# A four-layer graph network on one core: order of two loads, one addition for the marks, and two blocks of inverse norms read in place

**Profile.** The page is one execution under the profiler, slowest core; times in us unless marked ns, Lnnn a source line. Parts: engine busy times, 40 slices in busy tenths (PEclk is TensorE's granted clock), DMA queues, the critical chain, the costliest instruction groups (busy, mean ns, idle before and its releaser), DMA issues.

```text
span 1999.1 us, 32178 instructions
## 1 busy us (share of the span) xinstructions
PE 1316.2 (66%) x8485; PEld 861.0 (43%) x8485; DVE 1460.5 (73%) x3624; ACT 681.2 (34%) x1335; POOL 845.9 (42%) x909
## 2 busy tenths in 40 slices
PE   4899972045556555553586766349998776777677
PEld 3566651034445444442464444245555771111111
DVE  5899992278888888876578788582226425999998
ACT  3666610000000000001467777230001105766776
POOL 0000004267767777730146665300001007777755
PEclk9899995555555555555799899659997797888899
DMA  4899921032221112232213222300000213222211
GB/s 129 288 318 331 322 48 46 8 86 50 49 47 48 50 50 50 50 35 81 65 33 69 47 58 40 108 1 1 1 1 0 93 4 18 40 44 53 45 46 41
DMA packets 127400, 144.54 MB, mean 72 GB/s; under 512 B 25106, under 2 KB 110387, under 8 KB 126905
## 3 DMA queue, kind: packets, MB, share of 16 engines
q1 hardware_dynamic: 101472, 93.08, 15.8%
q0 software_dynamic: 25824, 50.18, 12.0%
HBM read 125.52 MB, written 17.66 MB: 72 GB/s over the span
## 4 chain that ended last, share of the span: by engine, by line
PE 32%; DVE 23%; issue 19%; DMA 8%; POOL 8%; DVEq 8%; ACT 1%; SPq 1%; ACTq 0%; POOLq 0%
PE ps L977 9%; PE ps L572 9%; PE ps L1032 4%; POOL arena L653 3%; DVE arena L1764 3%; PE ps L1128 3%; DVEq L1427 3%; PE ps L992 3%; DVE arena L1810 3%; DMA arena<-unit_rows,arena 2%; DVE arena L1770 2%; DVE ps L1419 2%; POOL sorted_lists L610 2%; POOL small L717 1%; POOL attended_rows L685 1%
## 5 line engine op out<-in xcount | busy, mean ns | idle before, releaser
L1032 PE MATMUL ps<-ident_bf,arena 128*128 128x128 bf16 x2272 | 268.0, 312 | 251.1 <-DVE small L1419 217.0
L1032 PEld LDWEIGHTS ps<-ident_bf,arena 128*128 128x128 bf16 x2272 | 230.8, 146 | 288.5 <-DVE small L1419 253.9
L632 POOL DMA_INDIRECT arena<-v_table,index_now x320 | 306.5, 958 | 103.9 <-issue 64.9
L1153 PE MATMUL ps<-arena 128*65 128x512 f32 x384 | 210.4, 676 | 47.4 <-DVE arena L1770 47.2
L708 POOL DMA_INDIRECT arena<-head_rows,arena x144 | 178.0, 1236 | 131.0 <-DVE arena L1759 80.5
L977 PE MATMUL ps<-arena,adj 128*128 128x385 bf16 x1024 | 211.3, 329 | 9.8 <-DVEq L1210 9.8
L653 POOL DMA_INDIRECT arena<-unit_rows,arena x144 | 138.8, 964 | 127.0 <-DVE arena L1573 49.8
L1251 DVE MAX8 arena<-ps 128x8 f32<-128x512 f32 x256 | 176.5, 690 | 8.9 <-PE ps L992 6.1
L1419 DVE CUSTOM_DVE_ANT_0 ps<-arena,ps,small 128x2048 f32<-128x2048 f32 x71 | 167.2, 2354 | 17.1 <-issue 13.2
L572 PE MATMUL ps<-arena,adj 128*128 128x384 bf16 x1024 | 170.0, 328 | 6.8 <-DVEq L1673 6.8
L1419 DVE CUSTOM_DVE_ANT_0 ps<-arena,ps 128x2048 f32<-128x2048 f32 x71 | 163.0, 2296 | 14.9 <-PE ps L1032 8.4
(11 more groups left out here) (267 smaller groups left out, 2239.9 us busy)
## 6 DMA issues: line engine op xcount, KB each, us to landing
arena<-adj_t SPq DMA_DIRECT2D x128, 512.0 KB, 5.3
arena<-v_table,index_now POOLq DMA_INDIRECT x320, 2.6
x_rows<-arena SPq DMA_DIRECT2D x2, 2048.0 KB, 11.4
arena<-unit_rows,arena POOLq DMA_INDIRECT x144
arena<-head_rows,arena POOLq DMA_INDIRECT x144
head_rows<-arena SPq DMA_DIRECT2D x1, 2112.0 KB, 6.7
unit_rows<-arena SPq DMA_DIRECT2D x1, 2096.0 KB, 7.1
v_table<-arena POOLq DMA_DIRECT2D x32, 64.0 KB, 4.6
```

The source lines that it names most:

```text
L632: pool.indirect_dma_start(gathered[:, s % SLOTS, :], None, table, bass.IndirectOffsetOnAxis(index_now[:, s:s + 1].bitcast(U32), 0)).then_i ...
L1032: ins = nc.tensor.matmul(ps[:, 4 * half + t // 4, (t % 4) * P:(t % 4 + 1) * P], column[:, tt:tt + 1].to_broadcast([P, P]), ident_bf[:], st ...
L1153: ins = nc.tensor.matmul(ps[0:FH + 1, 4 + b * 2 + h, :], cp[:, t, h, :], work3[w][:, h, :], start=(t == 0), stop=(t == T - 1))
```

**Timings so far.**

| what | us |
|---|---|
| median of three runs | 2001.67 |
| the profiled execution | 2000.77 |
| its span | 1999.1 |
| last store of a pooled row issued (L637) | 879.8 |
| dense rows done, `pooled` counted up (L1458) | 895.5 |
| VectorE, one operation on 128x512 f32 (L1466) / on 128x1024 f32 (L1764, mean) | 0.69 / 1.21 |
| busy VectorE, 896 to 926 | 14.87 of 30 |
| store of the inverse norms issued (L393) | 980.4 |
| last product for the units done (L1506) | 981.8 |
| landing of the store of the inverse norms ends VectorE's wait; clearing starts (L1513) | 982.8 |
| first product of the cosine steps (L1520) | 990.3 |
| last fetch of an own row issued (L653) | 1023.7 |

**Task.**

```python
h = jnp.maximum(_layernorm(x), 0.0)
out = jnp.maximum(adj @ (h @ weight) + bias, 0.0)
x = x + max_over_neighbours(out, adj)           # layer 0: graph pooling

h = jnp.maximum(_layernorm(x), 0.0)             # layer 1: cosine attention
norm2 = jnp.linalg.norm(h, axis=1, keepdims=True)
cos = beta[0] * (h @ h.T) / (norm2 @ norm2.T + 1e-07)
P = softmax(cos + (1.0 - adj) * -1e9, axis=1)
x = x + P @ h
# layer 2: normalized adjacency and a linear layer; layer 3: two attention heads
```

**Modification.** On SyncE's queue the reload of `pooled` now stands before the load of the first 16 partitions of x and before the wait for the dense rows. VectorE adds the marks to all of `xr` in one operation once x is loaded; in the loop one addition over four tiles takes the place of four fused ones. The first two blocks of inverse norms are read where they lie in `inv_bc`, once all of it is written and its row stored; only the third is loaded.

```diff
@@ SyncE
             sp.dma_start(xr[LIST_END:P], x_rows[LIST_END:P]).then_inc(sem("xr_in"), 16)
+            sp.wait_ge(sem("pool_put"), 16 * T)
+            sp.dma_start(pooled, pool_dram.rearrange("(i q) f -> q i f", q=P)).then_inc(sem("pooled_in"), 16)
             sp.wait_ge(sem("pooled"), 1)
             sp.dma_start(xr[0:LIST_END], x_rows[0:LIST_END]).then_inc(sem("xr_in"), 16)
-            sp.wait_ge(sem("pool_put"), 16 * T)
-            sp.dma_start(pooled, pool_dram.rearrange("(i q) f -> q i f", q=P)).then_inc(sem("pooled_in"), 16)
...
-            for j in range(BLOCKS):
-                if j >= 2:
-                    sp.wait_ge(sem("den1"), (j - 1) * T)
-                if j:
-                    sp.wait_ge(sem("inv_in"), j * 16)
+            for j in range(2, BLOCKS):
+                sp.wait_ge(sem("den1"), (j - 1) * T)
+                if j > 2:
+                    sp.wait_ge(sem("inv_in"), (j - 2) * 16)
                 inverse(j, j % 2)
@@ ScalarE
                 if g % T == 0:
-                    act.wait_ge(sem("inv_in"), g // T * 16 + 16)
+                    if g // T < 2:
+                        act.wait_ge(sem("inv_bc"), 2 + J)
+                        act.wait_ge(sem("inv_out"), 16)
+                    else:
+                        act.wait_ge(sem("inv_in"), (g // T - 1) * 16)
                 spread_norms(g, g % T, g % 4, g // T % 2)
...
-                    act.wait_ge(sem("inv_in"), j * 16 + 16)
+                    act.wait_ge(sem("inv_in"), j * 16 - 16)
@@ VectorE
             dve.wait_ge(sem("xr_in"), 32)
+            c.up(nc.vector.tensor_tensor(xr, xr, none.unsqueeze(2).to_broadcast([P, T, F]), ALU.add))
+            c.wait(dve)
             dve.wait_ge(sem("pooled_in"), 16)
...
                     nc.vector.tensor_tensor(four, four, ps[:, u, :], ALU.max).then_inc(sem("x0"), 1)
                     dve.wait_ge(sem("x0"), g2 * 2 + u + 3)
-                    for k in range(4):
-                        i = g2 * 8 + u * 4 + k
-                        ins = nc.vector.scalar_tensor_tensor(tile(xr, i), tile(pooled, i), col(none, i),
-                                                             tile(xr, i), ALU.add, ALU.add)
-                    ins.then_inc(sem("x0_sum"), 1)
+                    to = xr[:, bass.ds(g2 * 8 + u * 4, 4), :].rearrange("p k f -> p (k f)")
+                    nc.vector.tensor_tensor(to, to, four, ALU.add).then_inc(sem("x0_sum"), 1)
```

**Effect.** The edit saved 0.67% of the run time.

The changed kernel took 1988.83 us (median of six runs, 1986.63 to 1989.43) against 2001.49 us for the kernel before (six runs beside them). The ratio is 0.9933, with a 95% interval of 0.992 to 0.9946: faster by 0.7%, some 13 us. The profiled execution took 1986.63 us, with a span of 1984.9 us.

What follows compares the result with a forecast made beforehand. Where the change acts, one chain sets the time and its engines take turns. Gains of 3, 3.5 and 5 us (most of the last staying) sum to 11 to 12 us, giving 1990.5 us, range 1986.5 to 1994.5 us.

Steps and rivals of the forecast that it cites:

- The reload lands before the dense rows are done: Pooling stage: the pooled rows' reload is issued near 882 us and has landed before the dense rows finish at 895.5 us.
- What is left in front of the first maximum: Pooling stage: small load (4.3 us alone) and marks' addition (4.3 us) remain; first maximum near 905.7 us, a gain of 3 us.
- The loop gains 3.5 us: Pooling loop: one 128x512 addition replaces four small ones; a pass falls from 2.12 to near 1.65 us, PE's transposes still fitting.
- The norms in place gain 5 us: Cosine layer: inverse norms ready about 982.5 us; VectorE's clearing ends last at 985.3 us, against 990.3 us for the first product.
- The own rows just precede the scaling: Cosine layer: own rows, last fetched at 1023.7 us, land about 3 us later, just before their scaling moved to near 1027 us.
- Nothing later is touched: Behind the scaling of the own rows: the change affects nothing, so the summed gain of 11 to 12 us stands.
- The way to the other side: Small load and marks use up the early reload, loop waits for PE, own rows and slower TensorE clock take the rest: 2002 us.

**Why the prediction was right.**

The forecast was 1990.5 us (1986.5 to 1994.5) and the kernel took 1988.83 us, from 2001.49 us. The main cause of the gain is that two reloads from DRAM no longer stand on the path. At the pooling stage the pooled rows are reloaded while VectorE still works on the dense rows; at the cosine layer the inverse norms are read where they already lie. Three things show it. VectorE's idle time of 13.2 us for the reload fell to a wait of 4.38 us for a small load, and ScalarE's wait of 7.9 us for the norms fell to 0.62 us. In a kernel with only the norms read in place, the first product of the cosine steps came 59.2 us after the statistics of the sum (VectorE's first operation behind the pooling loop), against 64.6 us before (59.5 with the whole change). And with the marks left in the loop, so that only the order of the loads was changed at the pooling stage, the statistics started 23.0 us after the dense rows were done, against 30.3 us before (22.8 with the whole change).

The medians agree with this division by layers: with only the norms read in place the kernel was 4.3 us faster than the kernel before, with only the two parts of the pooling stage 8.5 us (1995.7 to 1991.35 and to 1987.22 us). That makes 12.8 us, against 12.7 us for the whole change, and 11.2 us when it was measured again. The share of the norms is the less certain one: up to the scaling of the own rows the traces give 5.9 us for it in the whole change and 6.35 us alone, the medians 4.3 us (2.2 to 6.0 by the interval).

Point by point:

- **The reload lands before the dense rows are done: right.** It was issued at 881.2 us (forecast 882) and had landed at 891.1 us, 3.4 us before they were done.
- **What is left in front of the first maximum is the small load (an estimate of 4.3 us) and the marks (4.3 us): right.** They took 4.3 us from issue to landing and 4.43 us. The first maximum was forecast 10.2 us after the dense rows, which left 1.6 us for the step from the end of the marks to it, with PE's transposes; that step took 1.9 us, and the maximum came after 10.8. So this term was 2.5 us and not 3. The change leaves a wait on the path here: PE's first transposes read only the dense result, but they wait for a count (`x0`, L1466) that VectorE gives behind the marks (in its row 13.55 us of idle time end at 903.67 us, when the marks are added). Whether giving it earlier saves part of the 1.9 us was not run.
- **The loop gains 3.5 us: too small.** A pass took 1.50 us (12.03 over 8), not the estimated 1.65. The estimate left 0.27 us a pass beside the two operations of 0.69 us, nearly as before the change (2.12 less 0.69 and 1.18 us is 0.25); measured were 0.12 us. Idle times of 0.28 to 0.36 us stood before every second pass before, and of 0.04 to 0.11 us after. The forecast was also worked out short: eight passes of 1.65 us would gain 3.8 us. The loop gained 4.9 us. This is the term that was most off.
- **What the sum hid is that the two pooling parts overlap.** Read as stretches of the two traces, the early reload brings 2.5 us and the shorter loop 4.9 us. Undone one at a time, they are worth 2.7 us (the reload behind the small load again) and only 0.2 us (the marks in the loop again, no more than the same stage differs between traces), and undone together 7.5 us. With the reload issued only behind the small load, the addition of the marks (4.43 us) is hidden behind the reload and the shorter loop is pure gain, 30.3 to 25.5 us. With the early reload the addition stands on the path and eats what the loop gives. So of the 7.5 us, the order of the loads gives 7.3 by itself, and nearly nothing is left for the marks.
- **The norms in place gain 5 us: right.** The first product came 5.1 us earlier against the statistics, and VectorE's clearing ended last, as forecast.
- **The own rows just precede the scaling: wrong in the detail, with small effect.** The prediction moved the scaling by 5 us only, near 1027 us, just behind the last own row (1023.7 and about 3 us). But the steps in front of it became 2.8 us shorter as well, because TensorE's clock was no longer low while they ran. Before, TensorE idled 5.56 us between its first dot products and the first weighing, and from there on its clock was 0.50, the level of 1.2 GHz, for six microseconds. After, it was 0.56 from 976 to 979 us, before the first weighing, and 1.00, the level of 2.4 GHz, from 979 us on, when the weighings began.

The kernel before, its clock by stretches of 3 us (PE, PEld, DVE, ACT, POOL, then granted clock):

```profile
992.00:995.00 3.00, 2.26 (x9) 2.22 (x10) 2.96 (x5) 2.67 (x5) 2.27 (x3) 0.50 0.33 91
995.00:998.00 3.00, 3.00 (x10) 2.04 (x9) 1.52 (x3) 1.26 (x2) 2.21 (x3) 0.50 0.22 50
998.00:1001.00 3.00, 3.00 (x14) 2.04 (x13) 1.29 (x2) 2.09 (x4) 2.39 (x3) 0.87 0.33 67
```

The changed kernel:

```profile
976.00:979.00 3.00, 3.00 (x5) 1.01 (x3) 2.71 (x5) 1.45 (x3) 0.00 (x0) 0.56 0.76 293
979.00:982.00 3.00, 3.00 (x19) 2.42 (x19) 2.97 (x6) 3.00 (x5) 1.71 (x2) 1.00 0.00 0
```

The kernel before, the first weighing and VectorE's fifth and sixth product (start, us, engine, line, [idle before <- releaser]):

```profile
992.74 2.06 PE L1074 MATMUL ps<-arena 128*128 128x129 f32 x8 [5.56 <-DVE arena L1525]
...
996.61 0.69 DVE L1520 TENSOR_TENSOR arena<-arena,ps 128x512 f32<-128x512 f32 x1 [1.38 <-PE ps L1068]
...
999.52 0.69 DVE L1520 TENSOR_TENSOR arena<-arena,ps 128x512 f32<-128x512 f32 x1 [1.61 <-PE ps L1068]
```

The changed kernel, the sixth product:

```profile
983.30 0.69 DVE L1522 TENSOR_TENSOR arena<-arena,ps 128x512 f32<-128x512 f32 x1 [0.25 <-PE ps L1071]
```

And with the marks left in the loop and the norms in place, the first weighing:

```profile
980.42 1.13 PE L1077 MATMUL ps<-arena 128*128 128x129 f32 x8 [1.82 <-DVE arena L1528]
```

From the first product to the last masking before the scaling of the own rows, the steps took 41.3 us before (990.33 to 1031.67 us) and 38.6 us after (976.89 to 1015.45 us), 2.8 us less. Nearly all of it lies in two steps, those in which VectorE waits for TensorE's dot products at the low clock: from the fourth product to the sixth it took 5.68 us before (993.84 to 999.52 us) and 2.97 us after (980.33 to 983.30 us), and from the sixth on both kernels need 1.85 us a step on average. Eight matmuls of a weighing took 2.06 us at the lower level and 1.13 us at the higher. Of the 2.8 us the new wait for the own rows took 1.9 us back, which leaves 0.8 us. In the changed kernel with all the norms loaded again, both returned together: 6.47 us of idle time, the clock at 0.50 and 0.52 for six microseconds, and no wait for the own rows. How long TensorE idles in the changed kernel is less sure: the profile shows none before the first weighing, but the ends of its matmuls are modelled, and with the marks left in the loop the same place shows 1.82 us, with the clock at 1.00 before and behind it and the same steps. So here the low clock cost time only where it fell on these steps. With the own rows fetched ahead of the first neighbour rows, the wait vanished and the scaling came 1.9 us sooner; that the whole kernel gains by it is not shown. The Trainium skill (TensorE: Matmul & The Clock Gate, What's actually happening) calls the throttled state the default and says that activity releases it; by that, an idle gap can cost more than its own length. The two traces with a gap of 5.56 and 6.47 us agree; the one with a gap of 1.82 us shows no such cost.

- **Nothing later is touched: right within what can be seen.** The stretches behind differ by 1.4 us one way and 1.3 us the other, and the same stretches differ by as much and more between traces of other variants.
- **The way to the other side** was that the small load and the marks use up the early reload, the loop waits for PE and the own rows take back the rest. The first half is in part what happened to the marks. PE did not hold the loop: the maximum of the next pass began at most 0.11 us after the addition had ended. And the own rows took 1.9 us, not all.

The parts add up: 2.52 + 4.94 + 5.08 + 0.84 = 13.4 us in the traces, against 11 to 12 us forecast (3 + 3.5 + 5, with nothing for the clock) and a difference of the medians of 12.7 us. The mechanisms were those forecast; the median came out a little lower than forecast because the loop and the clock gave more than reckoned.

**What to carry to other kernels.**

A load whose source is ready early but which is queued behind a wait for something else pays its whole latency; here moving one load ahead of a wait on a queue was worth 7.3 us with the rest of the stage left as it was. When a change has two parts at one place, undo them one at a time and both together: one long operation that is free in the shadow of a load stands on the path once the load is moved away, and gains read off a ledger are then not what each part is worth. Data that was spread in SBUF and is loaded again a few microseconds later can often be read where it lies, and where TensorE would have idled meanwhile, the steps behind can gain from its clock as well (here 2.7 us), until the next arrival (here the own rows) ends last.

**What the runs showed of the hardware.**

- One operation over 128x4096 took 4.43 us, and one over 128x512 0.69 us, so 1.04 ns an element between the two sizes, which leaves 0.16 us that does not depend on the size. Four operations over 128x128 with a mark, of another kind, took 1.18 to 1.20 us. Four times 0.16 us and 512 elements give an estimate of 1.17 us, so such a part for each instruction would explain nearly all of the difference. The Trainium skill (VectorE: DVE Perf Modes, The TRN2 errata) says that an operation from SBUF pays a fixed extra cost per instruction and not a factor; a fixed part of 0.16 us agrees with that. Its formula there for an fp32 addition gives 4.42 us for 4096 elements, as an estimate, and 4.43 us was measured.
- The reload of the pooled rows landed in 9.8 to 10.2 us with nothing just ahead of it (five traces), and in 11.0 to 11.2 us right behind the small load (three traces). The small load took 4.3 to 4.6 us alone and 4.5 to 4.8 us with the reload behind it. So the reload is slowed by some 1 us; the ranges of the small load overlap, and an effect on it is not shown.
- The kernel before took 2001.49 us in one session and 1995.7 and 1996.25 us in the other two. A part worth 2 us cannot be told from such medians; the stretch inside the trace tells it, since up to the scaling of the own rows the same code repeated within about 0.4 us (123.4 and 123.8 us from the dense rows to there in the two traces of the changed kernel).
